# A fused attention and tree-MLP kernel: each slot's output matmuls placed ahead of its unit matmuls

## The edit

In TensorE's program of a slot, `leaf_outputs(g, s)` moves from behind the units of step s + 4 and the stage's products to the front. `turn_probs` of the last group and `attention_scores` stay behind the products. The programs of the other engines are the same.

```diff
                 for s in range(STEPS):
+                    leaf_outputs(g, s)
                     if s + AHEAD < STEPS:
                         hidden_units(g, s + AHEAD)
                     if j is not None:
...
                     if g > 0 and s == 1:
                         attend(g - 1)
-                    leaf_outputs(g, s)
                     if g + 1 == GROUPS and s == STEPS - 1:
                         turn_probs(g)
                     if s == at["scores"]:
```

## What the kernel has to compute

```python
x = x + xattn(layernorm(x), ctx, ctx)         # corr, top_k(9), softmax, rolled sum, @ Wo
y = layernorm(x)
def fff(y):                                    # once for q, k, v
    ...                                        # leaf = the four decisions
    sel = one_hot(leaf, 16)
    hidden = relu(einsum('nd,ldh->lnh', y, w1) + b1) * sel.T[:, :, None]
    return einsum('lnh,lho->no', hidden, w2) + sel @ b2
x = x + softmax(q @ k.T * scale) @ v
```

## Where the time went without the edit

| what | value |
|---|---|
| time, median of 3 (lowest to highest) | 226.79 us (226.66 to 227.64) |
| profiled execution: its own time, its span | 226.48 us, 224.7 us |
| TensorE busy | 213.8 us (95%) |
| VectorE, ScalarE, GpSimd busy | 157.6, 141.5, 135.5 us |
| granted TensorE clock | full in all 40 slices but the end of the last (0.99) |
| TensorE on the chain that ended last | 73% (ScalarE 10%, VectorE 9%, GpSimd 3%) |
| TensorE's waits for x_hi (routing, L619) | 2.0 us, 3 times, longest 0.9 us |
| one gating (L1176), one high part (L875), one full ReLU (L881) | 0.75, 0.63, 0.62 us |
| one low part on GpSimd (L476) | 1.30 us |

### One profiled run, no edit

One profiled execution on the slowest core, in us unless ns is written; L12 is line 12 of the kernel. 1 busy time (PEld: TensorE's weight loads), 2 busy tenths in 40 slices (PEclk: granted clock), 3 DMA queues, 4 the chain that ended last, 5 costly groups with the idle time before them and its releaser, 6 DMA issues.

```text
span 224.7 us, 3535 instructions
## 1 busy us (share of the span) xinstructions
PE 213.8 (95%) x1109; PEld 174.9 (78%) x1113; DVE 157.6 (70%) x380; ACT 141.5 (63%) x291; POOL 135.5 (60%) x129
## 2 busy tenths in 40 slices
PE   7998888999999899999999999999999999999993
PEld 6897785887888667778888787878876878888872
DVE  2678876796669994776599878685796536655463
ACT  3347663764835576586455798375659675888851
POOL 4283809587644567965644776098449721989820
PEclk9999999999999999999999999999999999999999
DMA  6999000039200000873400000973100029530001
GB/s 197 328 281 355 19 0 3 18 84 197 75 23 1 0 0 20 169 153 98 98 0 0 0 4 22 231 178 67 38 0 0 0 76 216 150 95 0 1 3 47
DMA packets 19171, 18.24 MB, mean 81 GB/s; under 512 B 1360, under 2 KB 18032, under 8 KB 19152
## 3 DMA queue, kind: packets, MB, share of 16 engines
q1 hardware_dynamic: 18960, 17.83, 32.1%
q10 hardware_dynamic: 192, 0.18, 0.3%
HBM read 16.56 MB, written 1.44 MB: 80 GB/s over the span
## 4 chain that ended last, share of the span: by engine, by line
PE 73%; ACT 10%; DVE 9%; POOL 3%; issue 2%; DMA 1%; DVEq 0%; another core or an unknown queue 0%; POOLq 0%
PE hid_ps L651 8%; PE hid_ps L653 8%; PE hid_ps L652 8%; PE mlp_ps L681 8%; PE mlp_ps L689 8%; PE mlp_ps L682 7%; POOL masked_lo L476 3%; ACT masked_hi L875 3%; PE mlp_ps L526 2%; DVE gated L1176 2%; PE turn_ps L569 2%; PE turn_ps L568 2%; PE hid_ps L660 2%; ACT w_raw L897 2%; PE turn_ps L594 2%
## 5 line engine op out<-in xcount | busy, mean ns | idle before, releaser
L476 POOL TENSOR_TENSOR masked_lo<-gated,masked_hi 128x512 fp32r<-128x512 f32 x74 | 94.7, 1295 | 56.8 <-ACT gated L881 55.8
L1176 DVE SCALAR_TENSOR_TENSOR gated<-hid_ps,b_col,w_raw 128x512 f32<-128x512 f32 x76 | 56.0, 747 | 29.1 <-PE hid_ps L653 22.2
L875 ACT ACTIVATE masked_hi<-gated 128x512 fp32r<-128x512 f32 x76 | 47.8, 629 | 45.2 <-DVE gated L1176 44.9
L881 ACT ACTIVATE gated<-gated 128x512 f32<-128x512 f32 x74 | 45.7, 618 | 0.0
L681 PE MATMUL mlp_ps<-masked_hi,w_hi 128*128 128x512 f32 x96 | 41.0, 427 | 0.0
L651 PE MATMUL hid_ps<-x_hi,w_hi 128*128 128x512 f32 x96 | 38.8, 405 | 0.0
L689 PE MATMUL mlp_ps<-masked_lo,w_hi 128*128 128x512 f32 x96 | 38.1, 396 | 0.0
L652 PE MATMUL hid_ps<-x_lo,w_hi 128*128 128x512 f32 x96 | 37.9, 395 | 0.0
L682 PE MATMUL mlp_ps<-masked_hi,w_lo 128*128 128x512 f32 x96 | 37.9, 395 | 0.0
L653 PE MATMUL hid_ps<-x_hi,w_lo 128*128 128x512 f32 x96 | 37.9, 395 | 0.0
L1187 DVE SCALAR_TENSOR_TENSOR masked_lo<-hid_ps,masked_hi 128x512 fp32r<-128x512 f32 x20 | 13.7, 687 | 11.3 <-ACT masked_hi L875 11.0
(11 more groups left out here) (158 smaller groups left out, 326.8 us busy)
## 6 DMA issues: line engine op xcount, KB each, us to landing
w_raw<-leaf_rows_dram SPq DMA_DIRECT2D x38, 256.0 KB, 4.6
w_raw<-w_dram SPq DMA_DIRECT2D x6, 512.0 KB, 8.4
ctx_sb<-ctx_dram SPq DMA_DIRECT2D x4, 256.0 KB, 6.8
out_dram<-x_all SPq DMA_DIRECT2D x3, 256.0 KB, 2.3
x_all<-x_dram SPq DMA_DIRECT2D x2, 256.0 KB, 4.7
x_all<-x_dram SPq DMA_DIRECT2D x1, 512.0 KB, 9.8
sel_raw<-sel_rows_dram SPq DMA_DIRECT2D x1, 432.0 KB, 10.0
leaf_rows_dram<-sel_raw SPq DMA_DIRECT2D x4, 96.0 KB, 1.7
```

The costliest lines, as they stand in the source:

```text
L476: nc.gpsimd.tensor_tensor(masked_lo[:, s % BUFFERS], gated[n % GATED_BUFFERS][:], masked_hi[:, s % BUFFERS].bitcast(F32), ALU.subtract).th ...
L875: nc.scalar.activation(masked_hi[:, s % BUFFERS], source, ACT.Relu).then_inc(masked_hi_done, 1)
L881: nc.scalar.activation(buf, buf, ACT.Relu).then_inc(gated_relu_done, 1)
L1176: nc.vector.scalar_tensor_tensor(gated[n % GATED_BUFFERS][:], hid_ps[s % HID_BANKS][:], b1_col[:, s:s + 1], masks[load % MASK_BUFFERS][:, ...
```

## Timing with the edit

Slower: a run takes 1.2% more time than it did.

| | before | after |
|---|---|---|
| time, median | 226.72 us (226.40 to 227.64, 4 runs) | 229.66 us (229.41 to 229.75, 4 runs) |
| ratio to before | | 1.0125, 95% interval 1.0107 to 1.0143 |
| profiled execution: its own time, its span | 226.48, 224.7 us | 229.41, 227.6 us |

The changed kernel takes 2.9 us more. The page of after: span, busy times, the chain that ended last by engine, and the third output matmul (count, busy us and mean ns, then idle time before it).

The account below looks back on a forecast made before the run. TensorE, 95% busy, was taken to bound the kernel. Waits of 0.4 + 0.9 + 0.1 less 0.4 us gave +1.0 us, cut to +0.8 us for backlog: 227.6 us, range 226.2 to 229.2 us.

Parts of the forecast that it names:

- No engine's work changes, and nothing on the path gets shorter: Whole kernel: the change removes and adds no instruction and shortens nothing on the path; no gain claimed.
- Units and products keep their distance from each other: All groups: so each step's old third-output start was set against the end of the next step's low part.
- The wait for x_hi in group 0 shrinks by 0.3 to 0.4 us: Group 0: TensorE's 0.9 us wait for x_hi may shrink because it has done outputs before it; -0.4 us in the sum.
- Group 1 waits 0.4 us for the low part of step 16: Group 1, behind VectorE's normalisation: low part ends near 124.85, its place is 124.47; 0.4 us of wait.
- Group 2 waits for the low part of step 16: Group 2: low part ends at 170.04, place 168.85, 1.2 us; less TensorE's 0.34 us x_hi wait before routing, 0.9 us.
- Group 3 holds, but for 0.1 us at its end: Group 3: step 4's low part, ready by about 191.2, still precedes 191.84; the last step's may cost 0.1 us.
- The strongest way to slower: Groups 1 and 2: VectorE's chain moves back 0.7 us, steps 16 to 20 wait; 2.5 us more, 229.3 us; slower 0.37.
- A wait behind a backlog gives something back: Whole sum: what such a wait usually gives back was taken off, from +1.0 us to +0.8 us.

## Review

### Why the prediction missed

The prediction was 227.6 us (226.2 to 229.2), no change leaning slower; it measured 229.66 us, 2.9 us slower.

The main cause: with the outputs first, the units and products of every group come 0.70 us later (0.93 us for the units of steps 12 and 20, behind the bias matmul of a new tree), and three of the four groups end nearly that much later, because the work of VectorE, ScalarE and GpSimd behind the units has no slack before TensorE needs its result late in the group. The groups lost 0.7, 0.9, 0.4 and 0.85 us: group 0 where the scores wait for the exponentials of the lags, group 1 at the low part of step 20, group 2 mostly at that of step 16, group 3 where the scores wait for the copy of k. With the outputs first in slots 0 to 13 alone, which delays the units and products that open that work, the kernel took 229.56 us, 2.75 us over before, and no output matmul is recorded as waiting for a low part. With the outputs first in slots 14 to 23 alone it took 227.45 us, 0.64 us over, all in group 3.

Point by point:

- *No engine's work changes, and nothing on the path gets shorter.* Right: TensorE was busy 214.2 us for 213.8.
- *Units and products keep their distance from each other, so what has to be looked at is where a low part comes too late for its output matmul.* This is the step that failed. The units and the products move together, but not what stayed in its old place of TensorE's order: the attention scores (slot 20 in group 0, slot 17 in group 3), and the outputs from slot 20 on, where no units are left. What these need, the exponentials of the lags, the copy of k and the low part of step 20, came 0.7 to 0.93 us later, and the sum had no term for that. It could be read from the trace before. In group 0 the scores already waited 0.15 us for ScalarE's `lag_exp`, and now 0.84 us:

```profile
84.62 1.13 PE L719 MATMUL turn_ps<-w_raw 128*128 128x128 f32 x8 [0.15 <-ACT lag_exp L849]
```

```profile
79.56 0.47 PE L619 MATMUL turn_ps<-x_hi,node_hi 128*128 128x512 f32 x1 [0.91 <-ACT x_hi L821]
...
85.26 1.13 PE L719 MATMUL turn_ps<-w_raw 128*128 128x128 f32 x8 [0.84 <-ACT lag_exp L849]
```

And in group 1 the low part of step 20, the first of four in a row on GpSimd, ended at 132.80 us before, and its matmul started at 132.85 us: no slack. The weight load ahead of that matmul had already waited for it:

```profile
131.52 5.05 POOL L476 TENSOR_TENSOR masked_lo<-gated,masked_hi 128x512 fp32r<-128x512 f32 x4 [1.50 <-ACT gated L881]
...
132.85 0.19 PEld L689 LDWEIGHTS mlp_ps<-masked_lo,w_hi 128*128 128x128 f32 x1 [0.30 <-POOL masked_lo L476]
```

- *The wait for x_hi in group 0 shrinks by 0.3 to 0.4 us.* It did not: 0.91 us for 0.92, as x_hi comes from VectorE's normalised x, which was as late as the units. With the outputs first from slot 14 on alone, where that normalisation is in its old place, the wait did shrink, to 0.21 us, and the scores waited 0.84 us instead: the gain had no way to reach the end of the group.
- *Group 1 waits 0.4 us for the low part of step 16.* This term was right: the wait is recorded as 0.28 us, and counted from start to start it held the matmul back by 0.44 us, as a matmul's record of 0.40 us otherwise overlaps the next by 0.17 us. But the group lost 0.9 us. The low part of step 20, which had no slack, came 0.91 us later within the group (1.55 us in all), by the delay of the units of step 12, and that is the loss (0.44 us of it already spent at step 16). With the outputs first only from slot 14 on, which leaves those units in place, group 1 lost nothing.
- *Group 2 waits for the low part of step 16, less 0.34 us that routing waited before: 0.9 us.* The mechanism was right, the size twice too large: the group lost 0.42 us. The waits for low parts (steps 14 and 16) are recorded as 0.16 and 0.83 us, and counted from start to start they cost 1.56 us with the matmuls right behind them. Counted in the same way, routing's wait had cost 0.80 us before, more than its recorded 0.34, and two smaller delays of products 0.3 us, and all of these are gone.
- *Group 3 holds, but for 0.1 us at its end.* Its low parts did hold. It lost 0.85 us in the attention scores, which wait for ScalarE's copy of k behind the high part of step 20, whose units were 0.93 us late; before, that copy ended 0.2 us ahead of the scores. With the old order put back in group 3 alone the kernel took 228.79 us, 0.9 us less than with the full change. I had looked at one kind of input of one kind of matmul only.
- *The strongest way to slower: the chain through VectorE moves back the whole 0.7 us, 229.3 us.* The delay did move through VectorE's work as a whole, but not to the place that was priced: groups 1 and 2 together lost 1.3 us, not 2.5, and the other 1.55 us arose in groups 0 and 3, in waits for other inputs than low parts. That 229.3 us lies near the measured 229.66 is luck. The range ended at 229.2 us, short even of this case.
- *A wait behind a backlog gives something back: 0.2 us off.* No row stood behind this, and no run shows a new wait giving something back. What fell away was older waits of TensorE in group 2, the one before routing, which the sum had already, and the two smaller delays of 0.3 us, which it had not.

TensorE is 94% busy after and 95% before, and that share did not show that the ends of the groups were set elsewhere. The Trainium skill, in "Perfetto Trace Analysis", section "Identifying the Most-Contended Engine", says that matmul busy time is not a good measure for how far TensorE is from its limit. The trace agrees: the busy time is nearly the same (214.2 us for 213.8, the latter from four records fewer) where the time differs by 2.9 us.

What stays open: how much of the loss in groups 0 to 2 comes through the late units and how much through the late stage products, as every run moved both, though in group 1 it is for the units of step 12 that VectorE waits last before its unbroken work; what share of the chain behind them is VectorE's and how much ScalarE's and GpSimd's, as taking 0.14 us from VectorE gave each of these groups 0.12 to 0.15 us but no larger cut was made; and why group 3 lost 0.41 us when the outputs came first in slots 0 to 13 alone.

### What to carry to other kernels

In a software pipeline, ask of a reordering which step comes later by it, at the start of the loop, and look at what stays in its old place (here the scores, and the outputs once the units have run out) and what waits there already: the delay was paid nearly one to one in three of four groups, however much slack the middle showed. Check every input of these places, each back to its own producer through the in-order queue of its engine (here a copy of k behind an unrelated high part), and not only the buffer that the moved instruction reads. Here it was better for TensorE to put the units, which open the other engines' work, ahead of the outputs, which no engine waits for until a tree is done.

### What the runs showed of the hardware

VectorE's normalisation of 128 x 128 took 0.34 us alone, and up to 1.33 us when GpSimd was making a low part (1.30 us) beside it; cutting it to 16 of 128 columns changed four of them from 3.08 to 2.94 us. The Trainium skill, in "SBUF — State Buffer", section "Who interferes with whom", says that a `tensor_scalar` in a two-port mode and a GpSimd operation share one pair of ports, and that the one that comes second is fully blocked until the first ends. The trace agrees with the blocking: two of each four operations took 1.30 to 1.33 us with 16 columns as with 128, and in group 1 each ended 0.03 to 0.09 us after the low part beside it; that the operation runs in such a mode no run shows.
